# Unit-matrix multiplies in four kinds of waits on TensorE

**Trace summary.** How to read it: one execution, slowest core, us unless ns; L and a number is a source line. 1 busy time by engine, 2 the same in 40 slices (tenths; PEclk the granted TensorE clock), 3 DMA queues, 4 the chain that set the end, 5 groups by cost and what they waited for, 6 DMA issues and landing times. The chain is left out here.

```text
span 1108.1 us, 25980 instructions
## 1 busy us (share of the span) xinstructions
PE 863.0 (78%) x10175; PEld 617.1 (56%) x10175; DVE 799.6 (72%) x1846; ACT 571.4 (52%) x1299; POOL 453.3 (41%) x288
## 2 busy tenths in 40 slices
PE   4174399689648787179877989898898989868888
PEld 3052254678526566125555767676676767644457
DVE  4889786778764333868879678586958777788964
ACT  3062154467524333456766574647465574346774
POOL 4001130487326665558503363433335262608710
PEclk9687699899759999589989999899999999998989
DMA  5321000400241111200010000000000000000001
GB/s 150 98 62 77 0 1 1 158 2 2 68 161 44 43 44 42 73 1 1 2 49 1 26 2 25 2 25 3 25 4 25 15 13 3 3 1 2 1 2 38
DMA packets 27125, 35.92 MB, mean 32 GB/s; under 512 B 7835, under 2 KB 20444, under 8 KB 26238
## 3 DMA queue, kind: packets, MB, share of 16 engines
q1 hardware_dynamic: 21310, 27.84, 7.9%
q0 software_dynamic: 2496, 5.12, 1.7%
q10 hardware_dynamic: 3200, 1.31, 0.5%
HBM read 26.98 MB, written 7.27 MB: 31 GB/s over the span
## 5 line engine op out<-in xcount | busy, mean ns | idle before, releaser
L1787 PE MATMUL soft_expert_ps<-soft_W,soft_slots 128*32 128x128 f32 x4096 | 139.1, 279 | 14.8 <-issue 8.6
L2058 DVE TENSOR_TENSOR soft_outs<-soft_expert_ps,soft_bias 128x512 f32<-128x512 f32 x128 | 87.2, 687 | 77.2 <-PE soft_expert_ps L1787 77.1
L1787 PEld LDWEIGHTS soft_expert_ps<-soft_W,soft_slots 128*32 128x32 f32 x4096 | 107.2, 111 | 47.2 <-issue 43.3
L925 POOL TENSOR_TENSOR l_prob<-l_prob,l_inv 128x1024 f32<-128x1024 f32 x48 | 91.3, 1901 | 53.4 <-DVE l_inv L1069 53.0
L1879 ACT ACTIVATE soft_slots<-soft_slot_ps 128x512 f32<-128x512 f32 x128 | 69.3, 593 | 81.6 <-PE soft_slot_ps L1773 79.8
L1960 POOL TENSOR_TENSOR l_ring<-l_ring,soft_inv 128x1024 f32<-128x1024 f32 x15 | 39.0, 2629 | 109.4 <-DVE soft_inv L2051 57.7
L1054 DVE TENSOR_REDUCE l_under<-l_score 128x16 f32<-128x1024 f32 x48 | 58.4, 1217 | 32.3 <-PE l_score L1132 14.4
L952 PE MATMUL l_turned<-ident,l_prob 128*128 128x128 f32 x384 | 56.4, 293 | 20.7 <-POOL l_prob L925 20.6
L1736 PE MATMUL soft_slot_ps<-phi,xnT 128*128 128x256 f32 x256 | 66.0, 415 | 7.5 <-ACT soft_spread L1867 5.6
L1960 POOL TENSOR_TENSOR soft_spread<-soft_spread,soft_inv 128x1024 f32<-128x1024 f32 x16 | 41.3, 2610 | 74.0 <-DVE soft_inv L2051 74.0
L1801 PE MATMUL soft_mix_ps<-soft_outs,soft_combT 128*64 128x128 f32 x1024 | 70.0, 279 | 1.5 <-DVE soft_acc L2074 1.5
(11 more groups left out here) (429 smaller groups left out, 2198.2 us busy)
## 6 DMA issues: line engine op xcount, KB each, us to landing
moe_w<-in_moe_W SPq DMA_DIRECT2D x2, 2048.0 KB, 10.0
soft_W<-in_soft_W SPq DMA_DIRECT2D x16, 256.0 KB, 2.7
kept<-early SPq DMA_DIRECT2D x1, 2048.0 KB, 6.3
l_keys<-in_moe_b SPq DMA_DIRECT2D x1, 2048.0 KB, 8.5
l_asked<-kept SPq DMA_DIRECT2D x1, 2048.0 KB, 13.2
ctxT<-in_ctxT SPq DMA_DIRECT2D x1, 1024.0 KB, 5.3
moe_rows<-xn_tok SPq DMA_DIRECT2D x4, 256.0 KB, 3.7
expert_rings<-moe_back SPq DMA_DIRECT2D x4, 256.0 KB, 5.4
```

The costliest lines, as they stand in the source:

```text
L925: nc.gpsimd.tensor_tensor(prob[t % 4][:], prob[t % 4][:], inv[t % 2][:].unsqueeze(2).broadcast_to(S16), ALU.mult).then_inc(share_done, 1)
L1787: last = nc.tensor.matmul(expert_ps[c][32 * j:32 * j + 32, h, tt, :], slots[u % 3][:, h, tt, 128 * c + 32 * j:128 * c + 32 * j + 32], W[i ...
L2058: nc.vector.tensor_tensor(outs[u % 3][:, c].rearrange("p h t d -> p (h t) d"), expert_ps[c][:].rearrange("p h t d -> p (h t) d"), bias[i % ...
```

**Timings so far.**

| what | value |
|---|---|
| median of 3 runs | 1110.68 us (1107.84 to 1112.83) |
| profiled execution: time, span | 1109.92 us, 1108.1 us |
| mean granted TensorE clock | 0.905 of full speed |
| TensorE matmuls, busy | 863.0 us (78%) |
| VectorE, busy | 799.6 us (72%) |
| ScalarE, busy | 571.4 us (52%) |
| GpSimd, busy | 453.3 us (41%) |

**Task.**

```python
x = x + _L0_xattn_ref(ctx_1024, _layernorm(x, axis=-1))
x = x + _L0_ffn_ref(_layernorm(x, axis=-1), ...)
x = x + _L1_xattn_ref(ctx_1024, _layernorm(x, axis=-1), ctx_1024, ..., 8)
x = x + _L1_ffn_ref(_layernorm(x, axis=-1), ...)          # 8 experts, the best 2 of each row
x = x + _L2_xattn_ref(_layernorm(x, axis=-1), ctx_1024, ctx_1024, mask, ...)
x = x + _L2_ffn_ref(_layernorm(x, axis=-1), ...)          # soft mixture: 64 experts of 32 slots
x = x + _L3_xattn_ref(_layernorm(x, axis=-1), ctx_1024, ctx_1024, ...)
x = x + _L3_ffn_ref(_layernorm(x, axis=-1), ...)          # 6 experts, routed by a 6-value code

# one attention, cut
energy = jnp.einsum('nhqd,nhkd->nhqk', q, k)
attn = jax.nn.softmax(energy / jnp.float32(np.sqrt(DH)), axis=-1)
out = jnp.einsum('nhqk,nhkd->nhqd', attn, v)
return out.reshape(...) @ Wo.T + bo
```

**Patch.** A helper multiplies the 128x128 unit matrix (bf16) by itself into columns 384 to 511 of a bank that has only its first 128 columns in use; nobody reads them. It is called in four kinds of places: 18 multiplies ahead of the scores of tile 2 and 8 ahead of the transposes in turns 2 and 3 of each attention; 12 and 8 around the transposes of the last norm group of each attention, the first of them behind a wait for the last tile's addition; and 24, 10, 10 and 10 around the norm groups at the end of the experts' step. In that step one wait moves to an earlier place and one, for the first group's variances, is new.

```diff
+def keep_busy(nc, core, idle_bank, n):
+
+    for _ in range(n):
+        nc.tensor.matmul(idle_bank, core.ident16[:], core.ident16[:], start=True, stop=True)
...
+            spare = out[:, 384:512]
             for i in R:
+                if i == 2:
+                    keep_busy(nc, core, spare, 18)
                 if there(i):
                     score_tile(i)
                 if there(i - 5):
                     put_out(i - 5)
                 if there(i - 4):
                     mix_tile(i - 4)
+                if i in (2, 3):
+                    keep_busy(nc, core, spare, 8)
                 if there(i - 2):
                     turn(i - 2, 0, turned_a, probT_a)
                     turn(i - 2, 1, turned_b, probT_b)
...
             for g in range(G):
                 if g == 2:
+                    pe.wait_ge(added, T)
+                    keep_busy(nc, core, spare, 12)
                     norm.turn(pe, 3)
+                    keep_busy(nc, core, spare, 8)
                 if read:
                     norm.ready(pe, g)
                     read(pe, g, mix).then_inc(read_done, 1)
...
             pe.wait_ge(core.loaded["l2"], core.l2["loads"])
             pe.wait_ge(raised_done, TILES)
+            pe.wait_ge(given_done, TILES)
+            spare = down[1][:, 384:512]
+            pe.wait_ge(norm.var_done, 1)
+            keep_busy(nc, core, spare, 24)
             norm.turn(pe, 0)
+            keep_busy(nc, core, spare, 10)
             norm.turn(pe, 1)
             pe.wait_ge(hiddenT_done, TILES)
+            keep_busy(nc, core, spare, 10)
             norm.turn(pe, 2)
             pe.wait_ge(takenT_done, TILES)
-            pe.wait_ge(given_done, TILES)
             queries.ask(pe, 0)
             queries.ask(pe, 1)
+            keep_busy(nc, core, spare, 10)
             norm.turn(pe, 3)
             queries.ask(pe, 2)
             queries.ask(pe, 3)
```

**Predicted.** The prediction took TensorE's half-clock running after short waits for the softmax as what could be saved: 2 + 1 + 1 + 1.7 - 0.5 = 5.2 us, so 1105.5 us, range 1099 to 1111.5.

**Effect.** About level: a run takes 0.47% less time than it did.

The kernel with the change took 1105.68 us (median of 7 runs, 1100.24 to 1108.15), the kernel before 1110.2 us (7 runs, 1107.84 to 1112.83): a ratio of 0.9953 with a 95% interval of 0.9932 to 0.9975, so 5.2 us less, between 2.8 and 7.5 us.

A forecast was written before the change was run, and what follows sets the result against it.

The forecast's parts named there:

- the fillings: First turns of the three attentions: multiplies in TensorE's waits for the softmax save 2, 1 and 1 us.
- the other places: Ends of the attentions and of the experts' step: 1.7 us gained in the second attention, 0.5 us lost in the third.
- the predicted mechanism: TensorE runs at 1.2 instead of 2.4 GHz after short waits; multiplies in the gaps save some of that slow running.
- The price of the multiplies: About 0.055 us each at full clock, twice that when slow: 18 take 1 us, 8 some 0.4 us.
- The mis-sized term: Fillings of the second and third attentions: transposes at 1.97 us nearly halved, counted as 1 us gained each.
- the scores of tile 4: First attention, two tiles after tile 2: perhaps as much as its 1.7 us once more, with only 8 multiplies ahead.
- the cut: Second and third attentions: GpSimd sets part of the pace, so only 1 us counted for each.
- The second attention's end: 20 multiplies hold the clock for the 32 slot matmuls behind it: 2.3 us if they do, 1.7 us counted.
- The other norm ends: First attention's end even; at the third, 20 multiplies delay routing by 1.1 us, of which faster reading returns about half.
- The experts' end: 54 multiplies mostly fill waits on VectorE; the last ten delay TensorE by 0.5 us, which faster queries return.
- the strongest way to a slower time: Clock still falls in remaining gaps; multiplies delay ready work at both reading ends and experts' end: some 3 us more, 1114 us.

**Why the prediction came out at the right time, and where its steps were off.**

The forecast was 1105.5 us and the measured time 1105.68 us, but that was luck in part, because two errors cancelled: the fillings (the first turns of the three attentions) were taken at little over half of what they are worth, and the other places as a small gain where they cost.

**The main cause: the clock in the fillings.** With the multiplies in the attentions' fillings alone the kernel took 1101.99 us, 7.2 us less than before (4.7 to 9.8 us), so they carry the whole gain. In the first turns of the first attention TensorE waited 2.30 us for the softmax, its granted clock fell to 0.50 of full speed, and 16 score matmuls took 3.65 us instead of 1.95 us. VectorE waits for those scores (over the three attentions 14.4 us of its idle time ended with them, 11.4 us after the change) and GpSimd for VectorE, so each slow stretch delays the pipeline. With 18 unit multiplies in the wait the clock stayed at 1.00 and the same scores took 2.02 us. This was the predicted mechanism. The price of the multiplies was forecast a little low: 18 took 1.17 us instead of 1 us, and 8 took 0.61 us instead of 0.4 us.

The Trainium skill says of this in "TensorE: Matmul & The Clock Gate", section "What's actually happening", that a gate ahead of the array passes either half or all of the pulses, by how busy the engine has recently been. The traces agree: the same scores take 3.65 or 2.02 us, and when the multiplies were cut to 8 of 128 columns, in the same places, they took 3.65 us again and the kernel 1113.45 us. That run does not part the columns of a multiply from the time it fills.

**The mis-sized term: the second and third attention.** The prediction counted 2, 1 and 1 us for the three fillings, the last two cut because GpSimd sets part of the pace there. The traces before and after differ by 2.8, 4.0 and 1.75 us, and with the multiplies in the fillings alone by 2.8, 3.0 and 1.3 us. The first is larger than forecast because the scores of tile 4, which the prediction only half counted on, gained as much as those of tile 2 (1.95 us instead of 3.58 us). In the other two the cut was wrong: GpSimd was itself waiting for VectorE, which works on TensorE's scores. Ahead of its normalisations it was idle for 19.0 us in the second and 14.7 us in the third attention before, and for 15.8 and 13.0 us after: 3.2 us less of waiting where 4.0 us were gained, and 1.7 us where 1.75 us were.

**The second attention's end** was to give 1.7 us through faster slot matmuls, the first work of the soft mixture behind it. That they get faster held: the first 32 took 7.42 us in all three traces with full-size multiplies there, and 8.8 to 10.3 us in four traces without. But the soft mixture as a whole took 426.0 to 426.1 us with them, and 428.9, 428.8, 426.1 and 426.0 us without: in half of these executions nothing was left. With multiplies of 8 columns, which left the slot matmuls at 10.21 us, it took 426.0 us too. Up to the second exchange of column peaks on TensorE (the matmuls `soft_swap_ps<-soft_tall`) the multiplies saved 1.4 to 2.9 us (39.8 us against 41.2 to 42.7 us), but in the two traces that were only some 1.4 us late there the rest of the step was 1.4 us shorter (384.8 against 386.1 us). Why is not shown.

**The other norm ends** were forecast as even in the first attention and as a loss of 0.5 us in the third, where faster reading was to return half of what the multiplies take. There TensorE has logits to read and no wait to fill, and 20 multiplies stand in front of them. Between traces that stayed at full clock the ends with multiplies were 1.0 us longer (14.4 against 13.5 us at the first, 8.5 against 7.5 us at the third), so there faster reading paid nothing back. Over all traces the lengths of either end with and without multiplies overlap. With the multiplies around the last norm groups of all three attentions alone the kernel took 1111.29 us, 1.6 us more than before (from 0.1 us less to 3.3 us more), where the prediction's terms made it a gain of 1.2 us.

**The experts' end**, with 54 multiplies around its norm groups, was forecast as even, on the ground that a faster clock would give back the 0.5 us of the last ten multiplies. That step failed: the clock did not rise sooner (still 0.50 from 466 to 470 us, and the first query matmuls at 3.40 us), and with these multiplies and their new wait alone the kernel took 1113.45 us, 3.9 us more than before (2.4 to 5.3 us). Only some 0.6 us of this show at that place; the rest is not located.

Measured singly the three parts add up to 7.2 less 1.6 less 3.9, 1.7 us gained, the whole change to 5.2 us. The intervals allow both, so whether the parts help each other is open. A kernel without the multiplies at the experts' end and at the third attention's end took 1102.62 us, 3.1 us less than the whole change, which points the same way without being clear of the spread.

Of the two halves of the strongest way to a slower time, one was that the gaps left over are still long enough for the clock to fall. In the fillings of the trace after it did not fall: full-clock scores followed 1.30 us of remaining wait, and transposes 2.09 us. But with the multiplies in the fillings alone it did fall in the third attention, in the scores right behind transposes that had waited the same 2.09 us, and these took 1.53 us instead of 1.09 us; so that the multiplies hold the clock in the third attention is not certain. The other half, that multiplies in front of ready work cost time, came true at the norm ends and the experts' end, at less than what the fillings brought.

**What to carry to other kernels.**

Filler multiplies pay where TensorE waits and the work right behind the wait is what the other engines wait for, as in the first turns of a softmax pipeline; put them inside the wait, and count what is left of it. They cost where TensorE has ready work behind them and in a stretch that stays at half clock, as at the experts' end, so test such places one by one: here one group of three brought 7.2 us alone, and the whole change 5.2 us. And profile the kernel before twice: one of the largest differences between the first two traces, 2.9 us in the soft mixture, came up again between two executions of the unchanged kernel.

**What the runs showed of the hardware that was not expected.**

- Multiplies did not always raise a clock that was down. At the experts' end, alone in the kernel, 44 unit multiplies over 13 us, with short norm transposes between them, left the granted clock at 0.50 (1.2 GHz); it rose only in the matmuls of 512 columns behind them (0.55 in their stretch, 1.00 in the next). At the first attention's end of the kernel without multiplies at the experts' end and the third attention's end, the clock fell to 0.50 at 290 us and was back at 1.00 from 294 us, behind 20 multiplies and four transposes; with the multiplies around the last norm groups alone it stayed at 0.50 behind the same work.
- A TensorE that the profile shows as busy can lose its clock. In the kernel with the multiplies around the last norm groups alone it fell at about 291 us, after transposes and the reading of logits by matmuls of 8 columns with no idle time between them; 16 such matmuls took 1.86 us before it fell and 3.52 us after.
- The length of a long step took one of two values: the soft mixture took 426.0 to 426.1 us in six of eight profiles and 428.8 to 428.9 us in two, on the same instructions, although in the six its beginning up to the second exchange of column peaks took anything from 39.8 to 43.3 us.
